# When a graph kernel's sums run: six and twelve in attention, and among the chain's pieces in the last SAGE pair

**Profiler page.** How to read it: one execution, slowest core, us unless ns; L and a number is a source line. 1 busy time by engine, 2 the same in 40 slices (tenths; PEclk the granted TensorE clock), 3 DMA queues, 4 the chain that set the end, 5 groups by cost and what they waited for, 6 DMA issues and landing times. The chain is left out here.

```text
span 3544.0 us, 58132 instructions
## 1 busy us (share of the span) xinstructions
PE 2640.1 (74%) x15797; PEld 1993.7 (56%) x15797; DVE 2429.9 (69%) x6652; ACT 1268.0 (36%) x4451; POOL 2552.3 (72%) x2669
## 2 busy tenths in 40 slices
PE   5577887888778856777766666646888888888887
PEld 3466666666666645555554555534565555555555
DVE  6678878778887834434343444436889999999897
ACT  4211111111111111111111111114777777777776
POOL 5577777777777757777777777746777777777773
PEclk8799999999999978888888888866999999999999
DMA  4334444444444435445445545433444444444442
GB/s 126 119 115 116 119 118 117 118 116 118 116 118 118 118 89 139 137 136 137 138 138 139 138 138 138 136 85 103 118 114 118 118 118 119 118 118 117 118 118 58
DMA packets 280833, 424.80 MB, mean 120 GB/s; under 512 B 116420, under 2 KB 198994, under 8 KB 280658
## 3 DMA queue, kind: packets, MB, share of 16 engines
q0 software_dynamic: 126560, 337.39, 34.0%
q1 hardware_dynamic: 108146, 52.96, 5.4%
q10 hardware_dynamic: 46080, 33.90, 3.0%
HBM read 373.01 MB, written 51.00 MB: 120 GB/s over the span
## 5 line engine op out<-in xcount | busy, mean ns | idle before, releaser
L808 POOL DMA_INDIRECT big<-msg,idx x1664 | 1581.6, 950 | 541.0 <-issue 519.7
L1117 PE MATMUL bank<-big,OH 128*128 128x257 f32 x3328 | 947.1, 430 | 282.6 <-DMA big<-msg,idx 282.6
L1321 POOL DMA_INDIRECT big<-msg,gidx x882 | 837.0, 949 | 324.8 <-issue 253.0
L1117 PEld LDWEIGHTS bank<-big,OH 128*128 128x128 f32 x3328 | 680.4, 215 | 415.9 <-DMA big<-msg,idx 301.4
L1686 ACT ACTIVATE big<-big,pr 128x64 f32<-128x64 f32 x2684 | 651.0, 340 | 0.0
L1441 DVE TENSOR_REDUCE cmax<-bank 128x4 f32<-128x512 f32 x882 | 599.3, 682 | 32.0 <-PE bank L1768 28.9
L1783 PE MATMUL bank<-big,OH 128*128 128x260 f32 x1764 | 598.9, 425 | 3.5 <-DVE big L1468 2.7
L1768 PE MATMUL bank<-mixedT,sel 108*128 108x128 bf16 x3528 | 362.1, 228 | 127.4 <-DVE cmax L1441 76.9
L1768 PEld LDWEIGHTS bank<-mixedT,sel 108*128 108x128 bf16 x3528 | 243.6, 101 | 324.6 <-DVE cmax L1441 230.8
L1783 PEld LDWEIGHTS bank<-big,OH 128*128 128x128 f32 x1764 | 279.9, 198 | 11.9 <-issue 5.7
L1147 PE MATMUL bank<-OH 128*98 128x128 f32 x1664 | 198.5, 277 | 96.4 <-DVE OH L972 96.4
(11 more groups left out here) (267 smaller groups left out, 3773.9 us busy)
## 6 DMA issues: line engine op xcount, KB each, us to landing
big<-msg,idx POOLq DMA_INDIRECT x1664, 2.8
big<-msg,gidx POOLq DMA_INDIRECT x882
msg<-y ACTq DMA_DIRECT2D x64, 130.0 KB
msg<-y ACTq DMA_DIRECT2D x64, 128.0 KB
root<-y ACTq DMA_DIRECT2D x64, 128.0 KB
root<-root SPq DMA_DIRECT2D x64, 128.0 KB
xw<-in_x SPq DMA_DIRECT2D x64, 128.0 KB
x<-x1n ACTq DMA_DIRECT2D x64, 128.0 KB
```

The costliest lines, as they stand in the source:

```text
L808: pool.indirect_dma_start(out=G[:, j, k, 0:D], out_offset=None, in_=msg[0:NODES, :], in_offset=bass.IndirectOffsetOnAxis(ap=idx[:, j, k:k ...
L1117: ins = pe.matmul(pagg[j][:, 0:D + 1], OH[:, j, k, :], G[:, j, k, 0:D + 1], start=(k == 0), stop=False)
L1321: pool.indirect_dma_start(out=G[:, j, k, 0:D + HEADS], out_offset=None, in_=msg3[0:NODES, :], in_offset=bass.IndirectOffsetOnAxis(ap=gidx[ ...
```

**Timings so far.**

| | before |
|---|---|
| median of 3 runs | 3540.66 us |
| the profiled execution, and its span | 3545.9 us, 3544.0 us |
| busy: PE, DVE, ACT, POOL | 2640.1, 2429.9, 1268.0, 2552.3 us |
| gathers of SAGE (L808) | x1664, 950 ns of GpSimd each |
| gathers of attention (L1321) | x882, 949 ns each |
| sums of attention (L1783) | x1764 matmul passes, 425 ns each as recorded |
| maxima of attention (L1441, VectorE) | x882, 682 ns each |

**Reference program.**

```python
h = relu(layernorm(x))                       # x: 6250 x 256
def sage(x, Wp, bp, Wl, bl, Wr):             # 106250 edges, sorted by dst
    xp = relu(x @ Wp + bp)
    aggr = segment_sum(xp[src], dst, n) / maximum(cnt, 1)[:, None]
    out = aggr @ Wl + bl + x @ Wr
    return out / maximum(norm(out), 1e-12)
x = x + sage(relu(sage(h, ...1)), ...2)
h = relu(layernorm(x))
feats = einsum('nf,hfo->hno', h, W)          # 4 heads of 64
z = s_self[:, src] + s_neigh[:, dst]         # s_*: feats weighed with a_self, a_neigh
e = where(z > 0, z, 0.2 * z) * edge_weight
alpha = softmax of e over the edges of each row src
out = x + relu(segment_sum(alpha * feats[dst], src) + bias)
```

**Change tried.** Three constants and orders change. In attention 12 of a list's sums are done in its own step and 6 in the next (before: 8 and 10); of the 12, eight stand among the spreads as before and four behind the exchange of the scores. In the last pair of each SAGE layer the last group's sums stand among the pieces of the chain, as in the loop. The empty thirteenth chunk of the last group is neither gathered nor summed. And the first stage's scatter of an empty block of slots moves from tile 46 to behind the last tile.

```diff
+LAST_CHUNKS = -(-(EDGES - (GROUPS - 1) * GE) // P)
@@ first stage, gpsimd
-                if tile == 46:
-                    pool.wait_ge(S4["begun"], 2)
-                    ...
-                    pool.indirect_dma_start(
+            pool.wait_ge(S4["begun"], 2)
+            ...
+            pool.indirect_dma_start(
@@ sage, gpsimd
-                    for k in range(CHUNKS):
+                    for k in range(CHUNKS if ahead else LAST_CHUNKS):
@@ sage, tensor
-                    beside = ahead and more
-
                     def next_rows(chunks):
                         ...
                         if chunks[0] == EARLY:
-                            pe.wait_ge(gathered_late[n], (R + (1 + j)) * (16 * (CHUNKS - EARLY)))
+                            missing = 0 if more else 16 * (CHUNKS - LAST_CHUNKS)
+                            pe.wait_ge(gathered_late[n], (R + (1 + j)) * (16 * (CHUNKS - EARLY)) - missing)
                         sum_rows(n, chunks)
-                    if beside:
+                    if ahead:
                         next_rows(range(0, 3))
...
-                    if beside:
-                        next_rows(range(EARLY, CHUNKS))
+                    if ahead:
+                        next_rows(range(EARLY, CHUNKS if more else LAST_CHUNKS))
                         carry(n, pe.snap(done + 1))
                     project(pe, S, done, wg if last else wpr2, D + 2 * HEADS if last else 2 * D)
-                    if ahead and not beside:
-                        next_rows(range(0, EARLY))
-                        next_rows(range(EARLY, CHUNKS))
-                        carry(n, pe.snap(done + 1))
@@ attention
-    SUMS_NOW = 8
+    SUMS_NOW = 12
...
+                if scores:
+                    exchange_scores(done3)
                 while now:
                     sum_rows(s, done, j, now.pop(0), scores, largest)
-                if scores:
-                    exchange_scores(done3)
```

More of the change, by code:

```diff
@@ L433, in _ @@
                     digit_rows((tile - 21) // 2, (tile - 21) % 2)
-                if tile == 46:
-                    pool.wait_ge(S4["begun"], 2)
-                    pool.wait_ge(S1["zeroed"], 48)
-                    pool.indirect_dma_start(
-                        out=slot_rows, out_offset=bass.IndirectOffsetOnAxis(ap=slot_i[:, 0:1], axis=0),
-                        in_=rows_sorted[:, :], in_offset=None, compute_op=ALU.add).then_inc(GS["slots"], 16)
+            pool.wait_ge(S4["begun"], 2)
+            pool.wait_ge(S1["zeroed"], 48)
+            pool.indirect_dma_start(
+                out=slot_rows, out_offset=bass.IndirectOffsetOnAxis(ap=slot_i[:, 0:1], axis=0),
+                in_=rows_sorted[:, :], in_offset=None, compute_op=ALU.add).then_inc(GS["slots"], 16)
         @block.vector
@@ L625, in deviations @@
                                ).then_inc(S1["std"], 1)
-            ahead = 4
             act.sem_inc(S1["counts"], 1)
@@ L641, in _ @@
                     message(tile - 1)
-                if tile % 2 and tile + ahead < NT:
+                if tile % 2 and tile + 4 < NT:
                     deviations((tile + 3) // 2)
@@ L854, in body @@
                         wait_here(sp, gathered[j], (R + 1) * (16 * EARLY))
-                        wait_here(sp, gathered_late[j], (R + 1) * (16 * (CHUNKS - EARLY)))
+                        missing = 0 if ahead else 16 * (CHUNKS - LAST_CHUNKS)
+                        wait_here(sp, gathered_late[j], (R + 1) * (16 * (CHUNKS - EARLY)) - missing)
                         load_idx(sp, S, g, j)
```

**After the run.** Run time went down by 0.75%.

| | before | changed |
|---|---|---|
| median | 3540.66 us (3538.48 to 3551.84, 5 runs) | 3516.76 us (3514.77 to 3519.34, 5 runs) |
| ratio | | 0.9925, 95% interval 0.991 to 0.9941 |
| the profiled execution's span | 3544.0 us | 3515.0 us |
| SAGE 2's first gather | 1284.52 us | 1285.30 us |
| attention's first gather | 2365.40 us | 2358.05 us |

The forecast was 3507 us, range 3495 to 3521: the direction and the range hold, and the gain is 10 us smaller than the 34 us forecast. In the one pair of traces attention gives 1178.6 - 1157.0 = 21.6 us, of 24 forecast; everything ahead of it gives 7.4, of 10. Together that is 29.0 us, 5 more than the medians give: the five runs of the kernel before lie up to 13 us apart, so one pair of traces places the parts only to a few us.

A forecast was written before the change was run, and what follows sets the result against it. In attention VectorE paced the steps, with GpSimd's gather queue nearly the bound and becoming the full bound at 22.6 us a step. Attention 24 and SAGE 10 us: 3541 - 24 - 10 = 3507 us, range 3495 to 3521.

The forecast's parts named there:

- Main cause, attention: Attention: VectorE sheds 1.5 us of waits a step, GpSimd becomes the bound at 22.6 us; 24 us less.
- the tail: Attention, after the last gather: about 3 us less.
- GpSimd's short waits: Attention, GpSimd waiting for a free buffer: about 15.6 us of short waits go.
- the one wait of 8.5: Attention's start, GpSimd's one wait of 8.5 us for a free buffer: some 5 us of it go.
- What the left-over sums give within a step: Attention step, six left over instead of ten: VectorE sheds roughly 1.5 us, buffers come free some 4 to 5 us sooner.
- The four sums behind the exchange cost nothing: Attention step: they delay the first spread by about 1 us, to near 2980.2; VectorE comes at 2980.75, so hidden.
- the strongest way to the slower side: Attention: first spread held 0.6 us past VectorE's maximum in 49 steps, no merge gain; +29 - 10, 3560 us; slower 0.03.
- SAGE, 5 us from each layer: End of each SAGE layer: last group's 13 sums (6.5 us) go among the chain's pieces; 5 us each, two give 10.
- the last chain itself would stay as it was: End of each SAGE layer: sums among the chain's pieces lengthen it by only about 0.5 us.
- The empty chunk and the moved scatter: SAGE's empty-chunk gather and matmul aren't on the critical path; the first stage's moved scatter gives nothing.

**Why the prediction was right about the direction, and its gain 10 us too high.**

The kernel took 3516.8 us, where 3507 were forecast from 3540.7: 24 us less, not 34. Attention brought 22 to 23 of the 24 us forecast of it; the SAGE layers brought 2 us in the timed run and 5 to 6 in the traces, of 10.

**Main cause, attention: right, 24 us forecast, 22 to 23 measured.** The forecast said that fewer left-over sums free VectorE at the merge by about 1.5 us a step, that GpSimd's gathers then become the whole bound at 22.6 us a list, and that only GpSimd's waits (24.1 us) and a little of the tail can be had. With attention's part alone the kernel took 3522.0 us against 3544.9, ratio 0.9935 (0.9919 to 0.9952). GpSimd's waits for a buffer fell from 24.1 us to 4.0, VectorE's for the last sum from 53.6 to 4.1, and 59.6 us of new waits for gathered rows took up what VectorE had won. With one gather of eighteen left out of 45 lists the changed kernel lost 53 to 57 us, near one gather's 1.25 us on each list, and the kernel before about 4 us (0 to 8): the bound has moved from the sums and maxima to the gathers. The Trainium skill, "DMA: Bandwidth & Descriptors", section "SWDGE vs HWDGE vs iDMA", has a core of GpSimd compute the descriptors of each DMA issued from it in software; the trace agrees as far as it goes: each gather holds GpSimd 949 ns, though no row shows what it does in them.

**By part:** the last gather ends 19.6 us sooner after the first one (1125.4 to 1105.8 us), where 15.6 + 5 = 20.6 were forecast, and the tail behind it is 2.1 us shorter (53.2 to 51.1), where 3 were. The time saved up to there is the time that GpSimd no longer waits for a free buffer. That its size came near is in part luck, as two misses nearly cancel. The forecast took all 15.6 us of GpSimd's short waits, but 0.30 us pass between any two gathers, in these 14 waits too, so only 11.4 us could go. And it took 5 us of the one wait of 8.5, of which all but the 0.30 went: the longest wait for a buffer is 0.3 us in the changed kernel. 11.4 + 8.2 are the 19.6 us measured.

**What the left-over sums give within a step: right.** In the steps read, a list's last left-over sum ends 3.8 us after the step's first maximum in place of 8.9, so its buffer comes free 5.1 us sooner (4 to 5 forecast), and VectorE's merge comes 1.9 us sooner (1.5 forecast).

**The four sums behind the exchange cost nothing: right.** In the step read, the first spread ends at 2977.46 us and VectorE comes for it at 2978.15; over all of attention its waits for spreads are 21.5 us, where they were 28.9. But the place wasn't needed either: with all twelve sums ahead of the exchange the ratio was 0.9915 (0.9898 to 0.9931), as TensorE begins the last four while VectorE is still at its last maxima. So the strongest way to the slower side, a spread held up in each step, did not come about in either order.

**SAGE, 5 us from each layer: right in SAGE 2, wrong in SAGE 1.** With all but attention's part the kernel measured 0.9993 (0.9983 to 1.0004). The traces tell the layers apart, from the merge of the last group but one to the next stage's first gather:

| | last sums behind the chain (3 traces) | among its pieces (4 traces) |
|---|---|---|
| SAGE 1 | 33.5, 32.1, 33.7 us | 31.9, 34.0, 34.0, 34.2 us |
| SAGE 2 | 35.7, 35.7, 34.9 us | 29.4, 29.3, 29.0, 31.3 us |

SAGE 2 gives 5.7 us (35.4 to 29.8 in the mean), SAGE 1 nothing. The step that failed is that the last chain itself would stay as it was. In SAGE 1 the last group is merged about 4 us sooner after the group before it (18.3 to 14.1 us in the mean), but the way from there to the next gather grows by more than 4 us, from 14.3, 15.6 and 14.3 us to 18.8 and three times 19.6. Two things are in it. A block of 26 matmul passes (6.7 us) used to run right ahead of this chain, and TensorE's granted clock was 1.00 all along the chain; with the block gone the clock is 0.50 at the projection, which takes 3.78 us in place of 1.98. With repeats of the last group's twelve sums, whose result nobody reads, put among the chain's pieces the clock was 1.00, the projection 1.88 us, and the way 15.9 us, in one trace. The Trainium skill says in "TensorE: Matmul & The Clock Gate", section "What's actually happening", that the throttled state is the default and activity releases it; these traces agree. And TensorE now waits 1.20 us for ScalarE's copy of the window, which stands behind two stores and had been hidden by the block; that is read from the trace, and no run took it away. It fits what the repeats leave, 15.9 us against 14.3.

In SAGE 2 the last chain grew too, but only from 16.3 to 17.1 us in the mean, while its last group was merged 6.5 us sooner after the group before. The product that waits for the copy isn't in that layer's chain, and its projection ran at half clock already in the kernel before (2.13 us before and after).

**The empty chunk and the moved scatter: forecast to give nothing, and nothing speaks against it.** SAGE 1's first gather starts at 152.62 and 152.70 us, so the scatter moved nothing there. No run changed either of them alone.

**What stays open:** the traces put the SAGE part at 5 to 6 us, its timed run at 2, with an interval that reaches from a loss of 1.4 us to a gain of 6.

**What to carry to other kernels.**

When two engines take nearly the same time per step, price a relief of the first by the waits of the second: here 1.5 us a step over 46 steps looked like 70 us, and GpSimd's waits were what could be had: 24 us, less the 0.30 us that pass between any two gathers. The row that tells this is a queue that issues without gaps (18 x 1.254 us a list beside steps of 22.5 to 23.2). And work taken from in front of a chain of small steps that wait for each other is not all gain: it may have kept TensorE's clock up and hidden a copy.

**What the hardware showed beside that.**

TensorE's clock fell in the changed attention, although it does the same work in less time: 0.94 in place of 0.97 over 2500 to 3400 us. The new waits for gathers stop VectorE in mid-step and TensorE with it; after one of them, TensorE's next pieces run at half speed (start us, us, instruction):

```profile
2990.14 0.66 PE L1779 MATMUL bank<-big,OH 128*128 128x260 f32 x2
...
2993.55 0.40 PE L1764 MATMUL bank<-mixedT,sel 108*128 108x128 bf16 x4 [2.75 <-DVE cmax L1437]
...
2995.02 1.18 PE L1779 MATMUL bank<-big,OH 128*128 128x260 f32 x2
```

The same sum takes 0.66 us ahead of the wait of 2.75 us and 1.18 us soon after it; the granted clock is 1.00 in 2990 to 2993.5 us and 0.58 in 2993.5 to 2997. GpSimd's gathers follow each other without a longer gap all the while, so no cost of it is seen; no run took it away.
